# POOL takes one bias addition per tile in the second layer, and DVE scales both halves of the heads before it takes the maxima

### What does this kernel compute?

```python
q = l2norm(q) * q_scale
k = l2norm(k) * k_scale
sim = jnp.einsum('bhid,bjd->bhij', q, k) * SCALE
attn_bias = jnp.concatenate([null_bias, bias], axis=-1)
sim = sim + attn_bias
sim = jnp.where(causal, neg, sim)
attn = jax.nn.softmax(sim, axis=-1)
out = jnp.einsum('bhij,bjd->bhid', attn, v)
return ln(out.reshape(b, n, HEADS * DIM_HEAD) @ Wout, g_out)   # added to x
```

### Which lines change?

POOL gets a new step, `add_bias`, ahead of its two subtractions in each L1 tile: it adds the bias to the second half's scaled scores, in place. DVE no longer adds the bias of the second half; it adds that of the first. Its order in an L1 tile was scale, bias, maxima of the first half and then the same of the second; it becomes scale and bias of the first half, scale of the second, maxima of the first, maxima of the second. The maxima of the second half wait for POOL's addition. L0 and L3 are as before.

```diff
+        pool_biased = sem("pool_biased")
...
+            def add_bias(tile):
+
+                heads = slice(HALF, H)
+                pool.wait_ge(scores_used, 2 * tile + 2)
+                nc.gpsimd.tensor_tensor(sc_of(tile)[:, heads, 0:S], sc_of(tile)[:, heads, 0:S], W["L1"]["bias"][:, heads, :], ALU.add
+                                        ).then_inc(pool_biased, 1)
...
                     if t == 2 and before(u) is not None:
                         root(("y", u - 1))
+                    if UNITS[u][0] == "L1":
+                        add_bias(tile)
                     shift(tile, 0)
                     shift(tile, 1)
...
                     if cosine:
+                        if half:
+                            return
                         ve.wait_ge(scores_used, 2 * tile + half + 1)
                         own.add(tt(sc_of(tile)[:, heads, 0:S], sc_of(tile)[:, heads, 0:S], bias[:, heads, :], ALU.add))
                         return
...
                     if not cosine:
                         ve.wait_ge(scores_used, 2 * tile + half + 1)
+                    elif half:
+                        ve.wait_ge(pool_biased, tile - NG * TPG + 1)
                     nc.vector.tensor_reduce(mx[:, heads], sc_of(tile)[:, heads, :], AX_X, ALU.max).then_inc(max_ready, 1)
 
-                return ((scaled,) if cosine else ()) + (biased, top)
+                return (scaled, biased, top) if cosine else (biased, top)
+
+            def maxima_of(tile):
+
+                first, second = score_max(tile, 0), score_max(tile, 1)
+                return first[:2] + second[:2] + first[2:] + second[2:]
...
-                maxima = score_max(tile, 0) + score_max(tile, 1)
+                maxima = maxima_of(tile) if UNITS[u][0] == "L1" else score_max(tile, 0) + score_max(tile, 1)
...
-                    in_turn(score_max(tile, 0))
-                    in_turn(score_max(tile, 1))
+                    in_turn(maxima)
+                elif UNITS[u][0] == "L1":
+                    in_turn(maxima)
                 else:
                     in_turn(score_max(tile, 0))
```

### What does the profiler show before the change?

How to read it: one execution, slowest core, us unless ns; L and a number is a source line. 1 busy time by engine, 2 the same in 40 slices (tenths; PEclk the granted TensorE clock), 3 DMA queues, 4 the chain that set the end, 5 groups by cost and what they waited for, 6 DMA issues and landing times.

```text
span 452.7 us, 9271 instructions; the slowest of 8 cores (448.0 to 452.7 us)
## 1 busy us (share of the span) xinstructions
PE 395.0 (87%) x3678; PEld 303.4 (67%) x3686; DVE 291.8 (64%) x630; ACT 211.4 (47%) x382; POOL 160.6 (35%) x227
## 2 busy tenths in 40 slices
PE   5787997897998777999969599999999988999975
PEld 5666775665666555766646378888888867767653
DVE  2544877799446898428988955784655514548872
ACT  1563574555444534764435222432335366564541
POOL 5373454366300546103554600400000203555641
PEclk9696999998999998998989979999999999999999
DMA  6561200600000009000000005600000000000020
GB/s 190 95 150 54 65 4 1 135 20 0 1 0 3 2 11 310 30 1 1 3 1 0 1 0 124 135 1 1 1 0 2 0 1 1 1 2 1 2 70 25
DMA packets 24787, 16.39 MB, mean 36 GB/s; under 512 B 10896, under 2 KB 23976, under 8 KB 24744
## 3 DMA queue, kind: packets, MB, share of 16 engines
q1 hardware_dynamic: 24744, 15.80, 14.2%
HBM read 14.74 MB, written 1.06 MB: 35 GB/s over the span
## 4 chain that ended last, share of the span: by engine, by line
PE 58%; DVE 18%; issue 8%; POOL 7%; ACT 5%; DMA 2%; SPq 1%; ACTq 0%; DVEq 0%; POOLq 0%
PE y_ps L773 10%; PE proj_ps L687 8%; PE pair_ps L687 8%; PE scores_ps L893 6%; PE pv_ps L923 4%; PE y_ps L923 3%; POOL sc L1369 3%; PE prT_ps L737 3%; PE pv_ps L893 3%; PE prT_ps L893 3%; PE pv_ps L754 2%; DVE den L1739 2%; DVE sc L1719 2%; DVE mx L1729 2%; DMA wo_late<-in_L_cond_wg 2%
## 5 line engine op out<-in xcount | busy, mean ns | idle before, releaser
L1369 POOL TENSOR_TENSOR sc<-sc,mx 128x520 f32<-128x520 f32 x48 | 52.0, 1084 | 107.7 <-DVE mx L1729 107.6
L773 PE MATMUL y_ps<-wo_late,oT 128*128 128x256 f32 x240 | 66.4, 416 | 6.0 <-ACT oT L1103 4.6
L1121 ACT ACTIVATE prT<-prT_ps 128x512 f32<-128x512 f32 x48 | 28.5, 593 | 60.7 <-PE prT_ps L737 60.6
L773 PEld LDWEIGHTS y_ps<-wo_late,oT 128*128 128x128 f32 x240 | 46.3, 207 | 13.1 <-ACT oT L1103 5.7
L1378 POOL TENSOR_TENSOR pr<-sc,rc 128x512 f32<-128x512 f32 x48 | 51.1, 1064 | 0.0
L1739 DVE TENSOR_REDUCE den<-sc 128x8 f32<-128x520 f32 x48 | 33.1, 690 | 25.8 <-ACT sc L1116 25.8
L1386 POOL TENSOR_TENSOR rstd<-rs_in,minus_half 128x4 f32<-128x4 f32 (+2 forms) x16 | 15.2, 950 | 77.1 <-DVE rs_in L1484 76.5
L1116 ACT ACTIVATE sc<-sc 128x520 f32<-128x520 f32 x48 | 30.4, 634 | 25.9 <-POOL sc L1369 25.6
L773 PE MATMUL y_ps<-wo_early,oT 128*128 128x256 f32 x128 | 33.6, 397 | 4.9 <-ACT oT L1103 2.0
L737 PE MATMUL prT_ps<-ident,pr 128*128 128x128 f32 x192 | 30.9, 285 | 7.4 <-POOL pr L1378 7.4
L1729 DVE TENSOR_REDUCE mx<-sc 128x8 f32<-128x520 f32 x48 | 33.4, 695 | 4.3 <-DVE sc L1724 0.5
(11 more groups left out here) (354 smaller groups left out, 910.6 us busy)
## 6 DMA issues: line engine op xcount, KB each, us to landing
wq_landing<-in_L_cond_Wq SPq DMA_DIRECT2D x3, 1024.0 KB, 6.9
X<-in_x SPq DMA_DIRECT2D x4, 256.0 KB, 5.5
wo_early<-in_L_cond_Wo SPq DMA_DIRECT2D x1, 1024.0 KB, 9.1
wo_late<-in_L_cond_Wout SPq DMA_DIRECT2D x1, 1024.0 KB, 7.1
wo_early<-in_L_cond_w_down SPq DMA_DIRECT2D x1, 1024.0 KB, 6.0
wq_landing<-in_L_cond_w_gate SPq DMA_DIRECT2D x2, 512.0 KB, 7.8
qT<-in_L_cond_w_up SPq DMA_DIRECT2D x2, 512.0 KB, 7.9
wo_late<-in_L_cond_Wo SPq DMA_DIRECT2D x1, 1024.0 KB, 7.4
```

Of the source, the lines that this page charges most:

```text
L773: last = nc.tensor.matmul(y_bank(tile), oT[:, tile % 2, n, :], w["wo"][:, n, :], start=(n == 0), stop=(n == NP - 1))
L1369: nc.gpsimd.tensor_tensor(sc_of(tile)[:, heads, :], sc_of(tile)[:, heads, :], mx[:, heads].unsqueeze(2).to_broadcast([P, HALF, S + 1]), AL ...
```

### What were the times without the change?

| what | value |
|---|---|
| time, median of 3 runs (lowest to highest) | 455.55 us (455.12 to 455.94) |
| profiled execution: its own time; span of its slowest core | 454.41 us; 452.7 us |
| busy over the span: PE, DVE, ACT, POOL | 87%, 64%, 47%, 35% |
| chain that ended last: PE, DVE, issue, POOL, ACT | 58%, 18%, 8%, 7%, 5% |
| DVE bias addition of L1 (L1719), x16 | 692 / 979 / 1010 ns (min / median / max) |
| busy in 154 to 180 us (26 us): PE, DVE, ACT, POOL | 19.9, 23.8, 11.7, 13.1 us; granted clock 0.93 |
| busy in 206 to 232 us (26 us): PE, DVE, ACT, POOL | 22.4, 22.7, 13.4, 14.2 us; granted clock 0.96 |

### Faster or slower?

The edit cost 0.59% of the run time.

The changed kernel is slower: 457.95 us against 455.2 us (medians of 20 runs each), a ratio of 1.0059 with a 95% interval of 1.0042 to 1.0077, so about 2.7 us. In some executions of either kernel the cores of one die run at a lower clock and take several per cent longer, and the ratios here leave those out. The forecast was 456.6 us in a range of 454.3 to 458.6.

The account below looks back on a forecast made before the run. L1's softmax was taken as bound by a loop from DVE through POOL and ACT back to DVE, with little PE slack. Losses of 0.5 and 0.65 us, together 1.1, gave 456.7 us; predicted 456.6, range 454.3 to 458.6.

Parts of the forecast that it names:

- The addition moves to POOL, where there is idle time: L1 softmax, 8 tiles: 0.98 us leaves DVE, about 1.05 goes to idle POOL; second half gains 0.25 us a tile.
- The first half comes later and PE's chain behind it: Each L1 unit's first tile: exponentials move from 146.53 to about 147.65, next scores end near 151.1; 0.6 us lost.
- The second tile loses more, the third gives some back: L1: second tile's sums wait for exponentials, DVE enters third about 0.9 us late; there 0.25 to 0.5 us return.
- The sum at full clock: Over both L1 units: 0.5 us lost in the first and 0.65 in the second, together 1.1 us.
- The rival in the prediction: L1: copies and scores arrive early enough, 0.25 us gained per tile, 0.6 in one, about 453.5 us; chance of faster 0.2.

### Why was the prediction right in direction and mis-sized the loss?

**The main cause.** With the change the first half's subtraction waits for POOL's addition, its exponentials start 1.13 us later in the tile, and ACT, which works in program order, copies the second half of the previous tile's transposes only after them. PE's values and the next scores stand behind that copy. With ACT's copy put ahead of the exponentials in the first and third tile of each unit of four, and the rest of the change kept, the kernel took a ratio of 1.0006 (0.9990 to 1.0022) to before instead of 1.0059; the same reordering in the kernel before moved nothing (0.9999). So about 2.4 of the 2.7 us came by way of that copy, partly as a wait and partly through the clock that PE was granted after it.

**The addition moves to POOL, where there is idle time: right, and worth little.** It was put at 1.05 us on POOL and measured 1.17 to 1.19, against 0.98 us on DVE. The second half was to gain 0.25 us a tile. With the late copy out of the way the first period fell from 7.41 to 7.15 us, so that held.

**The first half comes later and PE's chain behind it: right, to 0.1 us.** The exponentials were to move by 1.12 us and moved by 1.13. The next scores were to come 0.6 us later than DVE wanted them in the first tile of each unit; at full clock the period grew from 7.41 to 8.08 us, by 0.67.

**The second tile loses more, the third gives some back: right in kind.** The forecast was 0.3 us more lost in the second tile and 0.25 to 0.5 returned in the third; measured 0.24, and 0.25 and 0.15. The stretch from the fourth to the fifth tile gave back 0.3 us, for which the forecast had no term. The sum at full clock was forecast as 1.1 us and is 91.85 - 90.75 = 1.1 us; that it fits so well is partly luck, as the terms that it did have measured 1.4 us: the first three tiles of the two units lost 0.66 and 0.76 us where 0.5 and 0.65 were forecast, and the 0.3 us came back unforeseen.

**The step that failed: the sum stopped at the wait and carried full-clock durations across it.** It took values of 1.09 us and scores of 1.11 us behind a wait of 1.56 us that its own shift lengthens to 2.7 us. In the trace the values took up to 1.98 us and the scores up to 1.95 us there, and the first period was 9.0 to 9.7 us on six of eight cores instead of 8.08. With PE kept busy for 1.9 us of that wait by matmuls that nobody reads, and the values as late as in the changed kernel, that period was 8.07 to 8.6 us on all cores and the kernel took a ratio of 1.0013 (0.9999 to 1.0026) instead of 1.0059. The clock's share of the measured 2.7 us is still known only roughly, as the filling moved the clock in other stages too, and as the forecast also had no term for what the change gave back: behind L1's last tile seven cores were 1.4 us faster, and the clock, which had been low there before (0.67 granted), was now full; that the one comes of the other is likely and not shown. Of the two long waits in the first tiles of the units, four cores had only the first unit's; for them the account is 1.1 us for the order, 1.0 for the clock and 1.5 back; on the slowest core, which had both, it is 1.1 and 2.1 us, and nothing back. The Trainium skill, in "TensorE: Matmul & The Clock Gate", section "What's actually happening", says that the array's clock is gated by how busy it has been of late; the trace agrees, with 1.00 granted after waits of 1.56 us and 0.50 in the stretch after one of 2.68 us. The length of the wait alone does not decide it: in the third tile of the first unit PE waited 2.88 us on every core, and on five of eight the values and scores behind it ran at full clock.

**The metric takes the slowest core.** In the profiled executions four cores lost only 0.4 to 0.7 us from the first L1 scale to their end (309.3 to 309.6 us before, 310.0 now), two lost 1.0 and 1.6, and the two on which the clock fell after both long waits lost over 3 us (312.5 and 312.7). The forecast followed one core. Over 18 executions of the changed kernel a core took 453.3 us on average and the slowest 456.0; over 21 of the kernel before it was 451.3 and 453.2. So the average core lost 2.0 us and the slowest 2.8: part of the measured loss is that the cores lie further apart.

**The rival in the prediction, that DVE's work sets the pace and each tile gains 0.25 us,** did not happen: on the slowest core DVE waited 3.8 us for scores. Its own sum was also off: seven gains of 0.25 us and one of 0.6 make 2.35 us, or 453.2 us, and not 453.5.

**Neither half of the change does better alone.** With DVE's new order but both bias additions on DVE the ratio was 1.0164 (1.0123 to 1.0205); with POOL's addition behind its first subtraction and DVE's old order it was 1.0193 (1.0168 to 1.0218). The first makes the first half still later (4.93 us after the first scale), the second makes the second half 0.7 us later. In the change the two parts soften each other.

### What carries over to other kernels?

When work is moved to an engine with idle time, follow what stands behind each result in the program order of every other engine, not only who reads it: here a copy that had nothing to do with the addition stood behind it on ACT. If a wait on PE is lengthened, price the matmuls after it at the lower clock as well, and look at several cores, because the slowest one sets the time. Taking 6 us of work off an engine gave nothing here, as it then waited 6.1 us for the engine that had taken the work over.

### What did the runs show of the hardware?

- In the first tile of each unit of the changed kernel, all ten waits of 2.65 to 2.69 us on PE were followed by a stretch at the low clock, and none of the six waits of about 1.1 us was. In the third tile waits of 2.88 us were followed by it on three cores of eight, and in the seventh (2.96 us) on all eight. What PE did ahead of the wait differed too, so this is no rule for the length of a wait.
- A low clock cost time only where something waited behind it. After the seventh tile's wait it lengthened no period (10.56 to 10.58 us on all cores). Just ahead of a unit's first tile it even shortened the wait that followed, from 2.68 to 1.13 us, as PE came later to it.
- A clock that is low early can be full later. In the kernel before it was at 0.67 from 2 to 6 us after the last tile's first scale (core 4), in the changed kernel at 1.00 there (core 1), and DVE came to the router's logits 1.2 us sooner. So neither a drop nor its removal can be priced by one place alone.
- DVE's bias addition, with both inputs in SBUF, took 0.69 us alone and 0.98 to 1.04 us beside a POOL operation, while its reductions stayed at 0.69 us beside the same ones. The Trainium skill, in "SBUF — State Buffer", section "Who interferes with whom", says that a DVE instruction with two SBUF inputs contends with a GpSimd instruction that reads SBUF, and that a reduction on trn2 never does; these numbers agree.
- POOL took 1.17 us to add two full 128x512 f32 operands and 1.04 us to multiply the same size by a broadcast of 8 values per row, and DVE took 0.69 us for the full addition: POOL took 1.7 times as long.
